# A graph network in one kernel: when run ends are joined, how projections start, and how table rows lie

**Trace summary.** How to read it: one execution, slowest core, us unless ns; L and a number is a source line. 1 busy time by engine, 2 the same in 40 slices (tenths; PEclk the granted TensorE clock), 3 DMA queues, 4 the chain that set the end, 5 groups by cost and what they waited for, 6 DMA issues and landing times.

```text
span 4549.1 us, 50659 instructions
## 1 busy us (share of the span) xinstructions
PE 2428.0 (53%) x12999; PEld 2099.6 (46%) x13026; DVE 1723.0 (38%) x4087; ACT 331.1 (7%) x949; POOL 2719.1 (60%) x2839
## 2 busy tenths in 40 slices
PE   5587665467663676649644449533343333433334
PEld 3477664466662666634444444333333333333333
DVE  5554334244333333355545565322231111322225
ACT  0000000000000000014100004100000000000000
POOL 0567770777743777730477750477757777577770
PEclk7555555555555555559655559655555555555555
DMA  1122220322212222308622218411111111111110
GB/s 30 38 62 57 57 48 21 65 55 57 55 26 52 56 57 55 70 15 340 186 51 51 51 31 330 144 26 26 26 18 32 26 26 26 25 26 26 26 26 8
DMA packets 192065, 273.33 MB, mean 60 GB/s; under 512 B 106161, under 2 KB 107721, under 8 KB 179493
## 3 DMA queue, kind: packets, MB, share of 16 engines
q0 software_dynamic: 90368, 97.84, 12.9%
q1 hardware_dynamic: 101625, 174.55, 11.5%
HBM read 161.45 MB, written 110.73 MB: 60 GB/s over the span
## 4 chain that ended last, share of the span: by engine, by line
POOL 54%; issue 20%; PE 15%; DVE 8%; DMA 2%; ACT 0%; POOLq 0%; SPq 0%; DVEq 0%; ACTq 0%
POOL ring L573 32%; POOL ring L557 22%; PE ps L982 6%; PE ps L936 2%; PE ps L838 1%; PE ps L767 1%; PE ps L879 1%; PE ps L757 1%; DVE onehot L1169 0%; PE ps L861 0%; DMA gat_nodes<-ends_table 0%; DVE arena L1282 0%; PE ps L881 0%; DVE arena L1285 0%; PE ps L802 0%
## 5 line engine op out<-in xcount | busy, mean ns | idle before, releaser
L557 POOL DMA_INDIRECT ring<-gat_table,idx_now x1248 | 1195.6, 958 | 641.9 <-issue 378.4
L936 PE MATMUL ps<-ring,onehot 128*128 x3328 | 761.2, 424 | 1236.1 <-DMA ring<-x_table,idx_now 660.5
L936 PEld LDWEIGHTS ps<-ring,onehot 128*128 128x128 f32 x3328 | 724.8, 330 | 1275.1 <-issue 1275.1
L573 POOL DMA_INDIRECT ring<-rel_table,idx_now x782 | 749.3, 958 | 603.2 <-ACT idx_now L702 365.5
L573 POOL DMA_INDIRECT ring<-x_table,idx_now x782 | 741.3, 948 | 321.4 <-issue 237.7
L879 PE MATMUL ps<-arena 128*128 128x80 f32 x2496 | 857.4, 447 | 60.5 <-issue 59.0
L879 PEld LDWEIGHTS ps<-arena 128*128 128x128 f32 x2496 | 681.1, 333 | 69.3 <-issue 69.3
L881 PEld LDWEIGHTS ps<-pick_ends,arena 128*88 128x88 f32 x2496 | 516.2, 267 | 0.0
L881 PE MATMUL ps<-pick_ends,arena 128*88 (+1 forms) x2496 | 467.0, 258 | 0.0
L1163 DVE TENSOR_SCALAR onehot<-iota,node_of,count 128x128 f32<-128x128 f32 x832 | 223.1, 370 | 402.6 <-PE ps L936 394.6
L982 PE MATMUL ps<-arena,x3T 128*128 128x512 bf16 (+1 forms) x1324 | 279.6, 368 | 3.0 <-ACT x3s L716 1.7
(11 more groups left out here) (266 smaller groups left out, 1958.0 us busy)
## 6 DMA issues: line engine op xcount, KB each, us to landing
arena<-node_rows SPq DMA_DIRECT2D x208, 256.0 KB, 3.3
rel_table<-arena SPq DMA_DIRECT2D x48, 1056.0 KB, 4.0
rel_table<-arena SPq DMA_DIRECT2D x48, 1024.0 KB, 3.9
ring<-gat_table,idx_now POOLq DMA_INDIRECT x1248, 2.5
ring<-rel_table,idx_now POOLq DMA_INDIRECT x782, 2.5
ring<-x_table,idx_now POOLq DMA_INDIRECT x782, 2.4
arena<-in_L_gnn_W SPq DMA_DIRECT2D x4, 1040.0 KB, 8.6
gat_nodes<-ends_table SPq DMA_DIRECT2D x3, 1000.0 KB, 5.6
```

The source lines that it names most:

```text
L557: pool.indirect_dma_start(out=ring[:, b, k, :], out_offset=None, in_=gat_table, in_offset=bass.IndirectOffsetOnAxis(ap=idx_now[:, 2 * b + ...
L573: pool.indirect_dma_start(out=rows[:, b * HALF + k, :], out_offset=None, in_=table, in_offset=bass.IndirectOffsetOnAxis(ap=idx_now[:, b, k ...
L936: ins = pe.matmul(flat[:, bass.ds(to[k], D)], onehot[:, q, k, :], rows_flat[:, bass.ds(row[k], D)], start=False, stop=False, skip_group_ch ...
```

**Starting point.**

- median of three runs: 4549.47 us (4549.17 to 4550.09)
- the profiled execution's own time: 4550.93 us
- its span in the trace: 4549.1 us
- GpSimd busy: 2719.1 us (60%)
- TensorE matmuls / weight loads busy: 2428.0 us (53%) / 2099.6 us (46%)
- VectorE busy: 1723.0 us (38%)
- ScalarE busy: 331.1 us (7%)
- mean granted clock of TensorE: 0.536
- chain that ended last, by engine: GpSimd 54%, issue 20%, TensorE 15%, VectorE 8%, DMA 2%
- gathers from `gat_table` (L557): 1,248, mean 958 ns, 22% of the chain
- gathers from `rel_table` and `x_table` (L573): 782 each, 32% of the chain

**Reference program.**

```python
def gat_layer(x, src, dst, W, a_src, a_dst, b):
    h = (x @ W).reshape(N, H, C)                       # H = C = 8
    alpha_s = jnp.einsum('nhc,hc->nh', h, a_src)
    alpha_d = jnp.einsum('nhc,hc->nh', h, a_dst)
    e = jax.nn.leaky_relu(alpha_s[src] + alpha_d[dst], NEG_SLOPE)
    m = jax.ops.segment_max(e, dst, num_segments=N)
    ex = jnp.exp(e - m[dst])
    denom = jax.ops.segment_sum(ex, dst, num_segments=N)
    alpha = ex / (denom[dst] + 1e-16)
    out = jax.ops.segment_sum(h[src] * alpha[:, :, None], dst, num_segments=N)
    return out.reshape(N, H * C) + b
loop = jnp.arange(N)
src, dst = jnp.concatenate([src, loop]), jnp.concatenate([dst, loop])
h = jax.nn.relu(gat_layer(x, src, dst, W1, ...))
h = jax.nn.relu(gat_layer(h, src, dst, W2, ...))
x = _layernorm(x + gat_layer(h, src, dst, W3, ...))
# then two relational layers (65 relations), and two stages that sum x[src] by dst
```

**Modification.** Three parts. First, the run ends of steps 0 to 311 are joined inside the layer: their maxima on VectorE in group 21, the exponential in group 22 and a spread of the gains over rows by ten DMAs of ScalarE's queue, the sums in group 23, three transposes on TensorE and a copy on ScalarE in group 24; steps 312 to 415 are joined after the last group. The last group's order on TensorE changes, and so does ScalarE's order of keeping ends and taking logits. Second, the output of layers 0 and 1 is made in two lots, 12 tiles and 13, each released to the projection at once, and bias and ReLU move into ScalarE's copy of the transposed tiles; the table is stored before the split of the node terms into parts. Third, tables in DRAM hold the rows partition by partition, and the indices are changed to fit.

```diff
+EARLY = 3 * ENDS            # 312
+FIRST_TILES = 12
+SCAN, COPY, ADD = 21, 22, 24
 # blocks(): the last block of four groups is unrolled too
-            with eng.Fori(1, BLOCKS) as j:
+            with eng.Fori(1, BLOCKS - 1) as j:
...
-            for b in range(2):
-                body(BLOCKS * DEEP + b, b, BLOCKS, False, b == 1)
+            for i in range((BLOCKS - 1) * DEEP, ITERS):
+                body(i, i % DEEP, i // DEEP, False, i == ITERS - 1)
 # SyncE
-                sp.dma_start(gat_table.rearrange("(t p) f -> p t f", p=P), ht).then_inc(r.table[0].sem, 16)
+                sp.dma_start(gat_table.rearrange("(p t) f -> p t f", t=TILES), ht).then_inc(r.table[0].sem, 16)
...
-                sp.dma_start(u, ends_table[0:TILES * P, :].rearrange("(t p) c -> p t c", p=P)).then_inc(r.ends_back.sem, 16)
+                sp.dma_start(u, ends_table[0:TILES * P, :].rearrange("(p t) c -> p t c", t=TILES)).then_inc(r.ends_back.sem, 16)
...
-                sp.dma_start(x_table.rearrange("(t p) f -> p t f", p=P), x[:]).then_inc(r.table[0].sem, 16)
+                sp.dma_start(x_table.rearrange("(p t) f -> p t f", t=TILES), x[:]).then_inc(r.table[0].sem, 16)
 # GpSimd
-                r.ends_ready.wait(pool, 1)
                 for b in range(4):
+                    r.ends_ready.wait(pool, 2 if b == 3 else 1)
 # ScalarE
+                    if bias is None:
+                        act.copy(o, turned).then_inc(pj.xT.sem, 1)
+                    else:
+                        act.activation(o, turned, ACT.Relu, bias=bias).then_inc(pj.xT.sem, 1)
...
+                    if isinstance(i, int) and i == COPY:
+                        spread_gains()
+                    if isinstance(i, int) and i == ADD:
+                        r.ends_T.wait(act, 1)
+                        act.copy(ends_out[:, 0:3, :], early_turned[:, :, HEADS:]).then_inc(r.ends_ready.sem, 1)
...
+                    if not first:
+                        ends_kept(i - 1)
                     if not (isinstance(i, int) and i == ITERS - 1):
                         take_logits(i + 1, (b + 1) % DEEP, j + (b + 1) // DEEP)
-                    if not first:
-                        ends_kept(i - 1)
+
+                def spread_gains():
+                    r.chained.wait(act, 1)
+                    act.activation(gains[:, :, 0:EARLY], gains[:, :, 0:EARLY], ACT.Exp).then_inc(r.gained.sem, 1)
+                    r.gained.wait(act, 1)
+                    for c in range(C):
+                        act.dma_start(row_gains[HEADS + c:HEADS + D:C, :, 0:EARLY], gains[:, :, 0:EARLY]).then_inc(r.gains_spread.sem, 16)
+                    for k in range(2):
+                        at = HEADS + D + k * HEADS
+                        act.dma_start(row_gains[at:at + HEADS, :, 0:EARLY], gains[:, :, 0:EARLY]).then_inc(r.gains_spread.sem, 16)
 # TensorE
+                def turn_ends():
+                    r.joined.wait(pe, 1)
+                    for b in range(3):
+                        ins = pe.transpose(early_turned[:, b, :], joined[:, b * ENDS:(b + 1) * ENDS], ident[0:MSG, 0:MSG])
+                    ins.then_inc(r.ends_T.sem, 1)
+                    r.ends_ready.wait(pe, 1)
...
+                        if isinstance(i, int) and i == ADD - 1:
+                            turn_ends()                     # in add(i, a, 0)
...
+                    if last:
+                        add(i - 1, (b - 1) % 2, 0)
+                        look(i * 2, 0)
+                        add(i - 1, (b - 1) % 2, 1)
+                        turn_logits(i, b, j)
+                        look(i * 2 + 1, 1)
+                        turn_maxima(i)
+                        return
...
-                for n in range(3):
-                    ins = pe.matmul(ps[0:MSG, 5 + n, 0:STEPS], spread[:], gains[:, n, :], start=True, stop=True)
...
+                pe.matmul(late_gains, spread[:], gains[:, :, EARLY:], start=True, stop=True).then_inc(r.spread.sem, 1)
+                r.joined.wait(pe, 2)
+                pe.transpose(late_turned, joined[:, EARLY:], ident[0:MSG, 0:MSG]).then_inc(r.ends_T.sem, 1)
 # VectorE, preparation
+            then(v.tensor_scalar(count[:].bitcast(I32), src_idx[:], P - 1, None, ALU.bitwise_and))
+            then(v.scalar_tensor_tensor(tmp_s, count[:].bitcast(I32), float(TILES * P - 1), tmp_s, ALU.mult, ALU.add))
+            done(v.tensor_scalar(src_idx[:], tmp_s, 1.0 / P, None, ALU.mult))
...
+                then(v.tensor_scalar(first_key, first_key, float(TILES), float(1 - TILES), ALU.mult, ALU.add))
+                then(v.scalar_tensor_tensor(first_key, tile_of[:], float(1 - TILES * P), first_key, ALU.mult, ALU.add))
...
+                then(v.tensor_scalar(low, chunk_src[:], P - 1, None, ALU.bitwise_and))
+                then(v.scalar_tensor_tensor(row, low, float(TILES * P - 1), chunk_src[:], ALU.mult, ALU.add))
+                then(v.tensor_scalar(chunk_src[:], row, 1.0 / P, None, ALU.mult))
 # VectorE, layers
             for pj, r in gats:
-                v.sem_inc(pj.inp.sem, 1)
                 project(pj, D + 2 * HEADS, ((ht, 0, None), (sm[0], D + HEADS, None)))
+                v.sem_inc(r.table_ready.sem, 1)
...
                 in_parts(w1[:, :, 0:LOOK], tuple((0, m * LOOK) for m in range(3)))
-                v.sem_inc(r.table_ready.sem, 1)
...
+                    if isinstance(i, int) and i == SCAN:
+                        chain_maxima(0, EARLY, SCAN - 1)
+                    if isinstance(i, int) and i == ADD - 1:
+                        r.gains_spread.wait(v, 16 * (C + 2))
+                        then(v.memset(gains[:, :, 0:EARLY], 0.0))
+                        chain_sums(0, EARLY, row_gains)
...
+                chain_maxima(EARLY, STEPS, ITERS)          # the eight steps of before, on 104 columns
                 r.spread.wait(v, 1)
+                chain_sums(EARLY, STEPS, late_gains)       # the five steps of before, on 104 columns
...
-                then(v.tensor_tensor(w1h, h_of.rearrange("p t (h c) -> p t h c", c=C), per_head(sm[2]), ALU.mult))
-                then(v.tensor_tensor(w1, w1, u[:, :, 0:D], ALU.add))
-                then(v.tensor_tensor(w2h, w1h, per_head(sm[4]), ALU.mult))
-                then(v.tensor_tensor(y[:], w2, gat_bias[:, r.layer, :].unsqueeze(1).broadcast_to(wide), ALU.add))
-                if r.layer < 2:
-                    then(v.tensor_scalar(y[:], y[:], 0.0, None, ALU.max))
+                parts = ((0, FIRST_TILES), (FIRST_TILES, TILES)) if r.layer < 2 else ((0, TILES),)
+                for t0, t1 in parts:
...
+                    then(v.tensor_tensor(heads(w1), heads(h_of), per(sm[2]), ALU.mult))
+                    then(v.tensor_tensor(w1[:, t0:t1, :], w1[:, t0:t1, :], u[:, t0:t1, 0:D], ALU.add))
+                    if r.layer < 2:
+                        then(v.tensor_tensor(heads(y[:]), heads(w1), per(sm[4]), ALU.mult))
+                        v.sem_inc(gats[r.layer + 1][0].inp.sem, 1)
```

More of the change, by code:

```diff
@@ L71 @@
 assert CW * D % PIECES == 0 and PIECES < ITERS
+SCAN, COPY, ADD = 21, 22, 24
+assert EARLY <= (SCAN - 1) * RUN and SCAN >= (BLOCKS - 1) * DEEP
 assert ITERS == DEEP * BLOCKS + 2 and 2 * ITERS % ROWS == 0 and STEPS == 4 * ENDS
@@ L236, in build @@
         gat_bias = sb("gat_bias", [P, 3, D])
+        bias_column = sb("bias_column", [D, 2])
         rel_bias = sb("rel_bias", [P, 2, 2, D])
@@ L253, in build @@
         rr = by_segment[:].bitcast(F32)[:, 0:TILES * 2 * D].rearrange("p (t c) -> p t c", t=TILES)
-        node_chain = nodeq[0:HEADS, 0, :].bitcast(F32)
-        run_end, run_on, run_in = (node_chain[:, n * STEPS:(n + 1) * STEPS] for n in range(3))
-        gains = gat_nodes[0:HEADS, TILES * (D + HEADS):TILES * (D + HEADS) + 4 * STEPS].rearrange("p (n s) -> p n s", n=4)
+        at_gains = slice(TILES * (D + HEADS), TILES * (D + HEADS) + 4 * STEPS)
+        gains = gat_nodes[0:HEADS, at_gains].rearrange("p (n s) -> p n s", n=4)
+        row_gains = gat_nodes[0:MSG, at_gains].rearrange("p (n s) -> p n s", n=4)
+        run_end = small[0:HEADS].rearrange("p a n -> p (a n)")[:, 0:STEPS]
         logits_ps, maxima_ps, iota_ps = ps[:, 6, 0:P], ps[:, 6, P:2 * P], ps[:, 6, 3 * P:4 * P]
@@ L263, in build @@
         ends_ps = ps[0:MSG, 7, 0:4 * RUN]
+        early_turned = ps[0:ENDS, 7, 128:128 + 3 * MSG].rearrange("p (b c) -> p b c", b=3)
+        late_gains = ps[0:MSG, 5, 0:4 * ENDS].rearrange("p (n s) -> p n s", n=4)
+        late_turned = ps[0:ENDS, 6, 0:MSG]
         x3_ps = ps[:, 7, 0:P].bitcast(BF16).rearrange("p (a n) -> p a n", a=2)
@@ L331, in __init__ @@
                     self.ends_kept = signal("ends_kept", ITERS * m)
[L332 to L338, removed]
+                    self.chained = signal("chained", 2 * m)
+                    self.gained = signal("gained", 2 * m)
+                    self.gains_spread = signal("gains_spread", 16 * (C + 2) * m)
+                    self.spread = signal("spread", m)
+                    self.joined = signal("joined", 2 * m)
```

(104 more changed lines are left out.)

**After the run.** Change in run time: -1.7%.

| | before | after |
|---|---|---|
| median | 4549.32 us (4547.62 to 4550.09, 4 runs) | 4470.79 us (4463.05 to 4473.73, 4 runs) |
| profiled execution's own time / its span | 4550.93 / 4549.1 us | 4469.99 / 4468.2 us |

The ratio is 0.9832, with a 95% interval of 0.9820 to 0.9843: 78.5 us faster, against 4477 us forecast.

The account below looks back on a forecast made before the run. GpSimd's row gathers, one every 1.25 us, set the attention layers' pace and stay unchanged; savings come where they pause. 4549.5 - 48 (tails) - 25 (between layers) - 3 (x_table stores) + 3 (preparation) = 4476.5, predicted 4477 us, range 4463 to 4493.

Parts of the forecast that it names:

- The tail: End of each of the three attention layers, last rows to next layer's first gather: 16 us less each, 48 us in all.
- The joining steps: Joining of run ends in each tail, up to the first scatter: 19.6 us falls to 7 us, about 12.5 us saved.
- The three scatters: In each tail, three of four scatters, 1.3 us each, move ahead: 3.9 us saved.
- The read back: In each tail, 5.67 us in 320-byte rows becomes one run per partition, estimated 4 us: 1.6 us saved.
- The extra work of the earlier groups: Early joining, 4 to 5 us on VectorE in groups 21 and 23, should fit its 6 us wait for a look.
- The new order in the last group: Last group waits for all matmuls of the group before; with the early transposes this costs about 2 us per tail.
- Between the layers: Two changes of layer: earlier matmuls without VectorE's bias and ReLU, earlier and shorter table store; about 12.5 us each, 25 us.
- the split left the path: At the two changes of layer, the table store no longer waits for the 5.3 us of splitting the node terms.
- the attention table's store: At each of two changes of layer, the table goes out by long rows: 1.8 us less.
- the store of `x_table`: Both stores of `x_table` give 1.5 us each, 3 us in all.
- The way to a slower kernel: New row order makes each of 2,812 row gathers 0.03 us longer, adding 84 us: 4560 us; slower by over 0.2%: 0.03.
- added: eight vector steps, of which 3 us show: In the preparation, eight added vector steps over 416 columns, of which 3 us show as added time.

**Why the prediction was right, and where a term of it missed.**

The forecast was 4477 us, faster by 72 us; measured were 4470.8 us, faster by 78.5 us. The forecast added up what each layer's tail, each change of layer and two stores would save, and took off 3 us for added steps in the preparation. The savings came out within 2 us of their terms; two gains in the preparation were left out.

**The main cause** is the joining of run ends. Before, after each attention layer's last group, VectorE, ScalarE and TensorE took turns over 416 columns while GpSimd, which sets the pace of the layer, stood still. Three quarters of that now runs in earlier groups, and three of the four scatters go out ahead. With this part alone (and TensorE's new order in the last group, which comes with it) the kernel took 4502.6 us against 4548.0 us: 45.5 us of the 78.5 us.

**The tail, forecast 16 us per layer.** Measured 16.0, 15.2 and 15.5 us. The joining steps, from the first maxima to the first scatter, went from 19.6 to 7.4 us (forecast 7). The three scatters left the path as forecast: from the scatter's start to the read back it was 6.1 us and is 2.2 us. The read back gained 0.9 us, not the estimated 1.6 us, and the new order of the last group took 1.0 us back. The extra work of the earlier groups was forecast to fit the time in which VectorE waits for TensorE's look (its lookup of the destinations' terms). It did: the timeline of the changed kernel, VectorE in groups 21 and 23 of layer 0.

```profile
607.63 0.79 DVE L1325 TENSOR_TENSOR_SCAN small<-pass_f,work 8x312 f32<-8x312 f32 x1
...
611.65 0.69 DVE L1332 TENSOR_TENSOR gat_nodes<-work,gat_nodes 8x312 f32<-8x312 f32 x1
612.50 0.56 DVE L1366 TENSOR_REDUCE arena<-ps 128x128 f32<-128x384 f32 x1 [0.16 <-DVE gat_nodes L1332]
...
615.39 0.56 DVE L1366 TENSOR_REDUCE arena<-ps 128x128 f32<-128x384 f32 x1 [1.88 <-PE ps L899]
...
648.39 1.10 DVE L1362 MEMSET gat_nodes<- 8x1248 f32 x1 [0.20 <-issue]
...
652.26 0.48 DVE L1347 TENSOR_TENSOR work<-work 88x312 f32<-88x312 f32 x1
...
655.77 0.56 DVE L1366 TENSOR_REDUCE arena<-ps 128x128 f32<-128x384 f32 x1 [1.85 <-PE ps L899]
```

The joining takes 4.7 us and 4.4 us, and the idle time before the second look's reduction shrinks from 6.1 us (in an untouched group) to 1.9 us; the group does not end later, since that reduction waits for TensorE either way: from the previous group's one-hot step (VectorE, 2,048 columns) to its own it is 20.2 us in group 21 and 20.1 us in group 23; the same steps of the kernel before, from 563 to 685 us, are 19.9 to 20.6 us apart. Group 24, which holds the three early transposes, grew to 21.2 us, yet the last rows were taken 450.4 us after group 0's one-hot step, as before (450.5 us).

**The new order in the last group, forecast to cost about 2 us with the early transposes.** Right in sign, a little less in size. The timeline of the changed kernel: the last rows are taken at 687.6 us, and their logits are transposed 7.5 us later, when TensorE has added the whole group before.

```profile
687.60 0.30 ACT L706 COPY arena<-ring 128x128 f32<-128x128 f32 x1 [4.56 <-DMA ring<-gat_table,idx_now]
...
695.12 0.45 PE L891 MATMUL ps<-ident,arena 128*128 128x128 f32 x1
695.61 0.42 DVE L1354 TENSOR_TENSOR_SCAN arena<-by_segment,ps 128x128 f32<-128x128 bf16 x1 [12.55 <-PE ps L891]
```

With TensorE's old order put back the last rows needed 14.0 us to VectorE's last weighing instead of 15.3 us, and 27.7 us instead of 28.65 us to the start of the joining, in each of three layers; the kernel took 4466.7 us. In the kernel before it was 13.9 us and 27.6 us, so the early transposes cost nothing there: the whole cost, 1.0 us a layer, is the order's.

**Between the layers, forecast 12.5 us twice.** Measured 12.0 and 11.9 us: from the first use of the read back to the projection 14.8 us became 9.2 us, the split left the path (5.3 us), and the store took 4.63 us instead of 5.79 us (forecast 1.8 us less, 1.2 us measured). The two lots with the move of bias and ReLU were not run alone; the traces show 5.6 us twice, of which bias and ReLU on VectorE had been 2.9 us (1.84 and 1.00 us in the chain of the kernel before). The medians leave 12.5 us for them (78.5 less 45.5 for the joining, 7.9 for the layout and 12.6 for the table's release), a difference of four medians and so rough.

**The layout.** Forecast for the read back, the attention table's store and the store of `x_table`: 1.6, 1.8 and 1.5 us; measured 0.9, 1.2 and 1.9 us. With the rows' new order alone, and its index steps, the kernel took 4540.1 us, 7.9 us less. The way to a slower kernel that the prediction named, gathers made longer by the new order of rows, did not come: the 1,248 gathers of the attention layers took 958 ns in the mean before and after, and GpSimd was busy for 2719.1 and 2718.9 us. The Trainium skill, "DMA: Bandwidth & Descriptors", section Specifications, puts the shortest transfer for full rate at 512 bytes. The traces agree in direction: with rows of 256 bytes the store of 0.8 MB took 5.18 us, and with 6,400 bytes 3.32 us; the read back of 1 MB with rows of 320 bytes took 5.67 us, and with 8,000 bytes 4.73 us.

**The step that missed: the preparation.** The prediction's only term there was "added: eight vector steps, of which 3 us show". The steps do show, 2.9 us. The chains of waits, first the kernel before, then the layout alone:

```profile
42.26 14.04 PE ps L802 x32
...
61.77 1.81 DVE arena L1074
...
100.65 3.61 DVE arena L1089
...
121.15 0.43 DVE relhot L1125
```

```profile
40.52 13.04 PE ps L802 x32
...
60.47 1.81 DVE arena L1077
...
98.77 3.61 DVE arena L1092
...
120.68 0.43 DVE relhot L1136
```

The three steps on the source indices follow the 32 matmuls: from their end to the next line it was 5.5 us and is 6.9 us. The other five stand between the last two lines: 20.5 us and 21.9 us. Even so group 0 started 6.2 us earlier in the changed kernel's trace, not 3 us later: 9 us away from that term. The prediction left out two gains, 7.7 us together, and the rest is no gain of the change. First, the signal that releases the table also holds TensorE's transposes of the edges' destination keys in layer 0, so moving it took the split off the path there too, a third time; the prediction counted two. From the projection's last copies to the step that uses the transposed keys it was 12.2 us and is 7.1 us. With that one line moved back it was 12.7 us, the transposes began 5.3 us later against the projection's end, group 0 started 5.0 us later, and the kernel took 4483.4 us. Second, the clearing of the run-end table goes out in long rows, and the weights that SyncE issues behind it land at 17.4 us instead of 20.1 us; with the layout alone they land at 17.7 us. The remaining 1.5 us are luck of the two executions: up to the projection's end TensorE's steps took that much less in the changed kernel's trace, though they are the same. The 32 matmuls took 14.04 and 12.85 us (granted clock 0.77 and 0.90 from 40 to 56 us), and the projection 17.8 and 17.0 us (granted clock 0.50, the level of 1.2 GHz, in its first 2.4 us before, and 0.78 in its first 3.2 us after). With only TensorE's old order in the last group put back, which leaves the preparation as it is, group 0 started at 239.94 us, 3.4 us earlier than in the kernel before instead of 6.2 us.

The chain of waits shows the second gain on SyncE's queue, where the issue of the first attention vector stands behind the clearing: first the kernel before, then the layout alone.

```profile
11.54 0.39 SPq L453
...
11.96 3.32 SPq L461
```

```profile
11.39 0.36 SPq L453
...
11.79 0.56 SPq L461
```

The smaller misses have the other sign: 1.3 us too much for the tails and 1.1 us for the stretches between layers, against 0.7 us too little for the stores of `x_table`. So the sum was off by 6 us in the medians and 7.5 us in the traces' stretches, and the forecast time came out well although the preparation had been read with the wrong sign.

**What to carry to other kernels.**

Work at the end of a stage, where every engine waits for it, is worth its full length when it is moved into a wait inside the stage; look for an engine's idle time before a step that another engine holds anyway (here 6.1 us, filled with 4.7 us at no cost). When a signal moves, list all who wait for it, in the first pass of a loop too: the same line was worth 5 us in the preparation beside 5 us at each change of layer. Reordering an engine's work at the last group must be judged by what the last data wait for: work that is ready but not urgent, put ahead of it, cost 1.0 us per layer. And before a few microseconds of a stretch are given to a change, compare that stretch in two kernels in which it is the same: here it differed by 2.8 us.

**What the runs showed of the hardware that was not expected.**

Making the rows of a 1 MB read 25 times longer saved only 0.9 us of 5.67 us, while for the 0.8 MB store to DRAM it saved 1.9 us of 5.18 us.

ScalarE was held while it issued its DMAs: eight to every eighth partition took 6.11 us on its queue and two more 1.87 us, 0.76 and 0.94 us each. In group 22 it had 11 us of idle time for it.

```profile
626.54 1.24 ACT L694 ACTIVATE gat_nodes<-gat_nodes 8x1248 f32<-8x1248 f32 x1
627.81 6.11 ACTq L697 DMA_DIRECT2D gat_nodes<-gat_nodes  x8
633.95 1.87 ACTq L700 DMA_DIRECT2D gat_nodes<-gat_nodes  x2
638.45 0.28 ACT L680 ACTIVATE ps<-arena 128x128 f32<-128x128 f32 x1 [10.67 <-DVE arena L1386]
```

The 32 matmuls that pick the edge lists early in the program took 14.04 us in the kernel before and 12.85 us after, with the same work. From 40 to 56 us the granted clock was 0.77 in the first and 0.90 in the second, between the levels of 1.2 and 2.4 GHz. Among the other traces they took 12.8 to 14.5 us. The longest, 14.47 us with a granted clock of 0.79 from 40 to 56 us, was in the kernel with TensorE's old order in the last group, whose preparation is that of the changed kernel (12.85 us); its projection ended 2.7 us later (88.55 us against 85.81 us for VectorE's last copies). So up to 2.7 us of a difference between two spans can come from there.
